# A gated cross block on eight cores: context staged with one scale per partition, x restored before it is turned

**Profiler page.** How to read it: one execution, slowest core, us unless ns; L and a number is a source line. 1 busy time by engine, 2 the same in 40 slices (tenths; PEclk the granted TensorE clock), 3 DMA queues, 4 the chain that set the end, 5 groups by cost and what they waited for, 6 DMA issues and landing times.

```text
span 83.5 us, 1228 instructions; the slowest of 8 cores (83.1 to 83.5 us)
## 1 busy us (share of the span) xinstructions
PE 63.8 (76%) x348; PEld 43.4 (52%) x348; DVE 68.0 (81%) x153; ACT 67.7 (81%) x110; POOL 48.7 (58%) x69
## 2 busy tenths in 40 slices
PE   0000297896699989979999999999899695997940
PEld 0000386692255446855547787664656484546920
DVE  2017997999995889899999989899998998888640
ACT  1669288899991999999999979997899999888200
POOL 4000499989993998995013007919999649933000
PEclk9999999999999999999999999999999999999999
DMA  0968999999999999999999100000000000000133
GB/s 0 289 149 255 332 345 294 318 361 365 357 314 330 330 349 365 365 310 338 326 357 365 51 0 0 0 0 8 0 0 0 0 0 0 0 0 4 48 114 97
DMA packets 3465, 14.89 MB, mean 178 GB/s; under 512 B 386, under 2 KB 1154, under 8 KB 1922
## 3 DMA queue, kind: packets, MB, share of 16 engines
q1 hardware_dynamic: 3312, 14.75, 53.2%
q10 hardware_dynamic: 146, 0.07, 0.3%
HBM read 14.29 MB, written 0.52 MB: 177 GB/s over the span
## 4 chain that ended last, share of the span: by engine, by line
PE 37%; ACT 20%; DVE 17%; POOL 9%; issue 7%; DMA 5%; SPq 0%; DVEq 0%; ACTq 0%
ACT ternary L473 12%; PE bank L1206 10%; POOL ctx_sb L372 9%; PE bank L1273 8%; PE bank L1162 6%; DMA x_sb<-own_dram 5%; PE bank L1133 3%; PE bank L1245 3%; PE bank L1238 3%; DVE cam L703 2%; ACT hi L559 2%; DVE lo L867 2%; DVE cols L758 2%; PE bank L1169 1%; PE bank L1260 1%
## 5 line engine op out<-in xcount | busy, mean ns | idle before, releaser
L473 ACT ACTIVATE ternary<-raw 128x2048 bf16<-128x2048 f32 (+1 forms) x12 | 19.4, 1620 | 0.0
L1206 PE MATMUL bank<-ternary,xqT 128*128 128x512 bf16 x64 | 15.3, 380 | 0.1
L390 POOL TENSOR_SCALAR ternary<-ternary 128x2048 bf16<-128x2048 int16 (+1 forms) x6 | 10.9, 1816 | 6.8 <-DVE ternary L796 4.7
L478 ACT ACTIVATE ternary<-raw,cols 128x2048 int16<-128x2048 f32 (+1 forms) x7 | 11.5, 1637 | 2.6 <-DVE cols L788 2.6
L1162 PE MATMUL bank<-ctx_sb,stage 128*128 128x512 f32 x16 | 8.1, 617 | 1.8 <-POOL ctx_sb L372 1.8
L385 POOL TENSOR_SCALAR ternary<-raw,cols 128x2048 int16<-128x2048 f32 x4 | 8.4, 2097 | 1.4 <-DVE cols L788 1.4
L1206 PEld LDWEIGHTS bank<-ternary,xqT 128*128 128x128 bf16 x64 | 5.9, 98 | 6.3 <-ACT stage L552 0.5
L1114 PE MATMUL bank<-ident,cam 128*128 128x128 f32 x2 | 0.9, 460 | 9.9 <-DVE cam L703 9.8
L1273 PE MATMUL bank<-ternary,raw 128*128 128x256 bf16 (+1 forms) x48 | 7.8, 307 | 0.8 <-ACT raw L573 0.8
L417 POOL TENSOR_TENSOR raw<-raw 128x512 f32<-128x512 f32 x4 | 6.9, 1741 | 1.8 <-DVE raw L889 1.8
L372 POOL TENSOR_SCALAR ctx_sb<-ctx_sb,cols 128x128 f32<-128x128 f32 x16 | 7.4, 482 | 0.2 <-DVE ctx_sb L748 0.2
(11 more groups left out here) (128 smaller groups left out, 166.5 us busy)
## 6 DMA issues: line engine op xcount, KB each, us to landing
raw<-w_gate_dram SPq DMA_DIRECT2D x4, 1024.0 KB, 13.3
raw<-w_up_dram SPq DMA_DIRECT2D x4, 1024.0 KB, 24.2
raw<-w_down_dram SPq DMA_DIRECT2D x4, 1024.0 KB, 32.5
ctx_sb<-own_dram SPq DMA_DIRECT2D x4, 256.0 KB, 6.4
x_sb<-own_dram SPq DMA_DIRECT2D x2, 256.0 KB, 3.9
out_dram<-x_sb SPq DMA_DIRECT2D x4, 128.0 KB, 2.4
ident<-identity_dram ACTq DMA_DIRECT2D x1, 64.0 KB, 3.5
had<-hadamard_dram SPq DMA_DIRECT2D x1, 64.0 KB, 6.8
```

Of the source, the lines that this page charges most:

```text
L390: pool.tensor_scalar(piece(ternary, m, i), piece(quotient, m, i), 1.0, -1.0, ALU.min, ALU.max).then_inc(ternary_done[m][i], 1)
L473: act.activation(share(ternary, m, i), share(raw, m, i), ACT.Abs, accum_out=wpart[:, SHARES * m + i:SHARES * m + i + 1]).then_inc(summed[" ...
L478: act.activation(piece(quotient, m, i), piece(raw, m, i), ACT.Copy, scale=winv[:, m:m + 1]).then_inc(rounded["scalar"][m], 1)
L1206: last = pe.matmul(dst[:, :], xqT[:, k, P * t:P * (t + 1)], ternary[:, m, at:at + D], start=(k == 0), stop=(k == KB - 1))
```

**Timings so far.**

| | before |
|---|---|
| median of three runs | 86.69 us |
| the profiled execution's own time | 85.35 us |
| its span, slowest core | 83.5 us (all cores 83.1 to 83.5) |
| TensorE busy | 63.8 us (76%) |
| VectorE busy | 68.0 us (81%) |
| ScalarE busy | 67.7 us (81%) |
| GpSimd busy | 48.7 us (58%) |
| DMA | 14.89 MB, mean 178 GB/s, nearly all in the first 45 us |

**Computes.**

```python
def quant_dequant_act_1x128(x):
    E, M, K = x.shape
    xb = x.reshape(E, M, K // BLK, BLK)
    amax = jnp.max(jnp.abs(xb), axis=-1, keepdims=True)
    safe = jnp.maximum(amax, ACT_EPS)
    q = (xb * (FP8_MAX / safe)).astype(jnp.float8_e4m3fn)
    return (q.astype(jnp.float32) * (safe / FP8_MAX)).reshape(E, M, K)

def quant_dequant_weight_128x128(w):
    E, N, K = w.shape
    wb = w.reshape(E, N // BLK, BLK, K // BLK, BLK)
    amax = jnp.max(jnp.abs(wb), axis=(2, 4), keepdims=True)
    ...

xq = quant_dequant_act_1x128(x)
wq = quant_dequant_weight_128x128(weight)
return jnp.einsum('emk,enk->emn', xq, wq)
...
def h_bitlinear(x, w):
    xq = act_quant(fwht(x))
    wq = weight_quant(w)
    return jnp.einsum('bsh,oh->bso', xq, wq)
gate = h_bitlinear(hidden_states, w_gate)
up = h_bitlinear(hidden_states, w_up)
return h_bitlinear(jax.nn.silu(gate) * up, w_down)
...
x = x + jnp.tanh(g_xattn[0]) * _L0_xattn_ref(_layernorm(x, axis=-1), ctx_2048)
x = x + jnp.tanh(g_ffn[0]) * _L0_ffn_ref(_layernorm(x, axis=-1), L0_ffn_w_gate, L0_ffn_w_up, L0_ffn_w_down)
```

**Patch.** The host lays the context out so that the 128 columns of one scale block lie over all four column blocks, in the partitions of one quarter: each partition of a block of 512 columns then has one scale. Scaling and restoring become one instruction of 512 columns instead of four of 128. The maxima are one column per block; they are turned by a product with the identity, reduced by quarters, and spread by a product of a 2-row operand. x is multiplied by its steps before it is turned, with its columns reordered in the write, and turned by plain transposes. The first tile's product with the context is made of sixteen products of 128 columns, the second's of four of 512. The maxima of the last quarter of the second rotation are kept in a PSUM bank. The lists of all engines, the bank table and the engines of some operations are set anew; the parts of the lists between those shown have some neighbours exchanged.

```diff
@@ -30,13 +30,13 @@
 CTX_SCALED_BY = ("act", "pool", "act", "pool")
-CTX_RESTORED_BY = ("pool", "pool", "pool", "pool")
-OUTPUT_BY = ("dve", "pool")
-LAST_BIT_BY = ("dve", "dve", "pool", "pool", "pool", "dve", "dve", "pool")
+CTX_RESTORED_BY = ("act", "pool", "pool", "pool")
+OUTPUT_BY = ("pool", "pool")
+LAST_BIT_BY = ("dve", "dve", "pool", "pool", "pool", "pool", "dve", "dve")
 Y_KEPT_BY = ("dve", "dve", "act", "act")
 CROSSED_BY = ("pool", "dve", "dve")
-Z_ROUNDED_BY = ("act", "act", "pool", "act", "act", "pool", "act", "act")
-Z_TURNED_KEPT_BY = ("act", "act", "act", "act", "act", "dve", "act", "act")
+Z_ROUNDED_BY = ("pool", "act", "pool", "act", "act", "act", "dve", "pool")
+Z_TURNED_KEPT_BY = ("act", "act", "act", "dve", "act", "act", "act", "act")
...
-        cam = sb("cam", [P, 2, P])
+        cam = sb("cam", [P, KB])
+        cleast = sb("cleast", [2, 2, P])
...
+        def by_rows(ap):
+            return ap.rearrange("p (j k r) -> p j k r", j=KB, k=KB)
...
-        xdiag = blocks(ternary[:, 2, 0:2 * T * KB * P].bitcast(F32))
+        xd = tiles(ternary[:, 2, 0:2 * XW].bitcast(F32), T)
+        ctx_blocks = tiles(ctx_sb[:, :], KB)
...
-            def x_diagonal(t):
-                pool.wait_ge(ident_loaded, 16)
-                pool.wait_ge(xstep_done, t + 1)
-                for k in range(KB * t, KB * (t + 1)):
-                    last = pool.tensor_scalar(xdiag[:, k, :], ident[:, :], xstep[:, k:k + 1], -1.0, ALU.mult, ALU.mult)
-                last.then_inc(xdiag_done, 1)
+            def x_dequantised(t):
+                pool.wait_ge(xq_done, t + 1)
+                for k in range(KB):
+                    at = D * t + P * k
+                    last = pool.tensor_scalar(by_rows(xd[:, t, :])[:, :, k, :], xv[:, at:at + P].rearrange("p (j r) -> p j r", j=KB),
+                                              xstep[:, KB * t + k:KB * t + k + 1], 1.0, ALU.mult, ALU.mult)
+                last.then_inc(xd_done[t], 1)
             def ctx_scaled(k):
+                own = slice(D * k, D * (k + 1))
                 pool.wait_ge(cscale_done, k // 2 + 1)
-                for n in range(KB):
-                    at = D * k + P * n
-                    last = pool.tensor_scalar(ctx_sb[:, at:at + P], ctx_sb[:, at:at + P], cscale[:, KB * k + n:KB * k + n + 1], 0.0,
-                                              ALU.mult, ALU.add)
-                last.then_inc(cv_pool, 1)
+                pool.tensor_scalar(ctx_sb[:, own], ctx_sb[:, own], cscale[:, k:k + 1], 0.0, ALU.mult, ALU.add).then_inc(cv_pool, 1)
             def ctx_dequantised(k):
+                own = slice(D * k, D * (k + 1))
                 pool.wait_ge(cq_done, k + 1)
-                for n in range(KB):
-                    at = D * k + P * n
-                    last = pool.tensor_scalar(ctx_sb[:, at:at + P], ctx_sb[:, at:at + P], cdq[:, KB * k + n:KB * k + n + 1], 0.0,
-                                              ALU.mult, ALU.add)
-                last.then_inc(cdq_pool, 1)
+                pool.tensor_scalar(ctx_sb[:, own], ctx_sb[:, own], cdq[:, k:k + 1], 0.0, ALU.mult, ALU.add).then_inc(cdq_pool, 1)
...
             first_rsqrt(0)
-            x_diagonal(0)
+            signed(7, 10, 2)
+            signed(4, 6, 1)
             signed(6, 10, 2)
-            signed(4, 6, 1)
             first_rsqrt(1)
             ctx_scaled(1)
-            x_diagonal(1)
             ctx_scaled(3)
-            ctx_dequantised(0)
+            x_dequantised(0)
             ctx_dequantised(1)
             ctx_dequantised(2)
-            signed(7, 10, 2)
             ctx_dequantised(3)
+            x_dequantised(1)
             signed(0, 4, 1)
+            first_output(0)
             w_round(0, 1)
             second_rsqrt(0)
             w_round(0, 2)
+            w_round(0, 3)
             second_rsqrt(1)
-            w_round(0, 3)
+            w_clamp(0, 2)
             w_clamp(0, 3)
-            w_clamp(0, 2)
-            w_clamp(1, 6)
+            first_output(1)
+            w_clamp(1, 5)
             cross(1)
-            first_output(1)
             last_bit(0, 1)
             last_bit(0, 3)
             w_round(2, 0)
             w_clamp(2, 0)
             round_z(2)
+            round_z(0)
             w_clamp(2, 2)
             w_clamp(2, 3)
             last_bit(1, 0)
-            last_bit(1, 3)
-            round_z(5)
+            last_bit(1, 2)
+            round_z(7)
...
                 act.wait_ge(cscale_done, k // 2 + 1)
-                for n in range(KB):
-                    at = D * k + P * n
-                    last = act.activation(ctx_u[k][:, P * n:P * (n + 1)], ctx_sb[:, at:at + P], ACT.Copy,
-                                          scale=cscale[:, KB * k + n:KB * k + n + 1])
-                last.then_inc(cv_act, 1)
+                act.activation(ctx_u[k], ctx_sb[:, D * k:D * (k + 1)], ACT.Copy, scale=cscale[:, k:k + 1]).then_inc(cv_act, 1)
...
                 act.wait_ge(cq_done, k + 1)
-                for n in range(KB):
-                    at = D * k + P * n
-                    last = act.activation(ctx_sb[:, at:at + P], ctx_sb[:, at:at + P], ACT.Copy,
-                                          scale=cdq[:, KB * k + n:KB * k + n + 1])
-                last.then_inc(cdq_act, 1)
+                act.activation(ctx_sb[:, own], ctx_sb[:, own], ACT.Copy, scale=cdq[:, k:k + 1]).then_inc(cdq_act, 1)
...
             first_total(0)
+            centred(0)
             first_total(1)
-            centred(0)
+            first_squares(0)
             centred(1)
             gates_limited()
-            first_squares(0)
             first_squares(1)
             x_scaled(0)
+            ctx_scaled(0)
             x_step(0)
-            ctx_scaled(0)
-            gates_kept()
             ctx_step(0)
             ctx_scaled(2)
             ctx_step(1)
             ctx_step(2)
+            x_scaled(1)
+            x_step(1)
             ctx_step(3)
-            x_scaled(1)
             keep_xT(0)
-            x_step(1)
+            ctx_dequantised(0)
             w_abs(0, 1)
+            gates_kept()
             w_abs(0, 2)
...
             magnitude(0, 2)
             magnitude(2, 1)
-            keep_zqT(3)
+            keep_zqT(2)
             magnitude(3, 1)
-            keep_zqT(2)
-            round_z(0)
             keep_zqT(1)
             keep_zqT(0)
             round_z(4)
-            round_z(6)
+            round_z(5)
             keep_zqT(4)
-            round_z(7)
             keep_zqT(6)
+            keep_zqT(5)
             keep_zqT(7)
...
                 dve.wait_ge(ctx_loaded[k], 16)
-                dve.tensor_reduce(cam[:, k // 2, KB * (k % 2):KB * (k % 2 + 1)], blocks(ctx_sb[:, D * k:D * (k + 1)]), AX_X, ALU.max,
+                dve.tensor_reduce(cam[:, k:k + 1], ctx_sb[:, D * k:D * (k + 1)], AX_X, ALU.max,
                                   apply_absolute_value=True).then_inc(cam_done, 1)
...
             def ctx_least(h):
-                one, own = slice(h, h + 1), slice(2 * KB * h, 2 * KB * (h + 1))
+                own = slice(KB * h, KB * (h + 1))
                 dve.wait_ge(camT_done, h + 1)
-                dve.tensor_reduce(cmax[:, one], tiny_camT[h], AX_X, ALU.max).then_inc(cmax_done, 1)
+                dve.tensor_reduce(cmax[0:2, own], tiny_camT[h].rearrange("p (k r) -> p k r", k=KB), AX_X, ALU.max).then_inc(cmax_done, 1)
                 dve.wait_ge(cmax_done, h + 1)
-                dve.tensor_scalar(cleast[:, one], cmax[:, one], 1e-6, 1.0 / E4M3_MAX, ALU.max, ALU.mult).then_inc(cleast_done, 1)
-                dve.wait_ge(cleast_done, h + 1)
-                dve.tensor_scalar(cdiag[:, own], ident[:, 0:2 * KB], cleast[:, one], None, ALU.mult).then_inc(cdiag_done, 1)
+                dve.tensor_scalar(cleast[:, h, :].rearrange("p (k r) -> p k r", k=KB), cmax[0:2, own].unsqueeze(2).to_broadcast([2, KB, P // KB]),
+                                  1e-6, 1.0 / E4M3_MAX, ALU.max, ALU.mult).then_inc(cleast_done, 1)
             def ctx_scale(h):
-                own = slice(2 * KB * h, 2 * KB * (h + 1))
+                own = slice(2 * h, 2 * (h + 1))
                 dve.wait_ge(cspread_done, h + 1)
-                dve.tensor_scalar(cdq[:, own], tiny_step[h], -1.0, None, ALU.mult)
+                dve.tensor_scalar(cdq[:, own], tiny_step[h], 1.0, None, ALU.mult)
                 dve.reciprocal(cscale[:, own], tiny_step[h]).then_inc(cscale_done, 1)
...
             first_mean(0)
             first_mean(1)
+            ctx_maximum(0)
+            first_variance(0)
             x_maximum(0)
-            x_maximum(1)
-            first_variance(0)
-            ctx_maximum(0)
-            first_variance(1)
             ctx_maximum(1)
             x_step(0)
             ctx_least(0)
             ctx_maximum(2)
+            ctx_scale(0)
             ctx_maximum(3)
-            ctx_scale(0)
+            first_variance(1)
+            x_maximum(1)
             ctx_least(1)
+            x_up(0)
+            ctx_scale(1)
```

(157 more changed lines are left out.)

22 lines of the change are left out of this document (11 added, 11 removed).

**Predicted.** It took GpSimd's restoring of the context in the first 30 us as the bound. Gains of 1.2 and 0.4 us, together 1.6 us, gave 83.75 us from profiled 85.35 or 85.1 from median 86.69; forecast 84.2 us, range 82.7 to 86.0 us.

**Outcome.** The edit cost 4.6% of the run time.

| | before | after |
|---|---|---|
| median | 86.17 us (4 runs, 85.33 to 87.61) | 89.19 us (4 runs, 88.96 to 89.49) |
| ratio of the undisturbed runs | 1 | 1.0465, 95% interval 1.0433 to 1.0497 |
| profiled execution's own time | 85.35 us | 89.49 us |
| spans of the eight cores | 83.1 to 83.5 us | 84.6 to 87.7 us |

The account below looks back on a forecast made before the run.

Parts of the forecast that it names:

- The last restore should end near 21.7 us and leave the path: GpSimd's restoring of the context's last block, one instruction of 0.69 us instead of four pieces, ends near 21.7 not 25.1 us.
- With x's codes placed earlier: Second tile's product with the context: placing x's codes earlier lets it start nearer to 24.8 us than 25.4 us.
- It starts near 25.4 us instead of 26.4 us: Second tile's product no longer queues behind the first's last block; with earlier x codes, the gain is 1.0 to 1.6 us.
- so I keep 1.2 us: Of 1.0 to 1.6 us gained, 1.2 us kept, as ScalarE's sums of the weights (3.78 us) are in the way.
- The stage after it is full on three engines and shifts as a whole: Stage behind the first 30 us and ScalarE's sums of the weights: full on three engines, it moves as one.
- Fewer roundings on ScalarE near the end give perhaps 0.4 us: End of the kernel: ScalarE has fewer roundings to do, a gain of perhaps 0.4 us.
- The case made for a slower result: GpSimd's rearranged x writes cost twice their row's time and TensorE waits near the end: 87.3 us; slower by over 2%, 0.09.

**Why the prediction was wrong.**

The forecast was 84.2 us, faster, from the kernel before's 86.69 us, with a range of 82.7 to 86.0 us; the change took 89.19 us, 4.65% more than the kernel before.

**The main cause.** The change made TensorE do critical work at its lower clock level. Its warm-up products (work whose result nothing uses) were moved ahead of the spread of the second context scales, and x's transposes now wait for GpSimd, so TensorE stood idle for 3.11 us shortly before the first tile's product. On the slowest core, core 7, sixteen passes of that product then took 3.78 us, where cores at the higher level took 2.05 us, and the first gate product started at 42.35 us instead of 37.98 us. Core 7 was 0.90 us behind core 5, which did these passes at the higher level, at x's first transposes, and 3.42 us behind it at the gate product: by that estimate 2.5 of the 4.4 us go with the level. With six throwaway products in the gap all eight cores took 2.05 us, and the ratio fell from 1.0465 to 1.0292 (1.0208 to 1.0375), though TensorE had more to do.

A second place is ahead of the first gate product: on core 3 waits of 0.46, 0.76 and 0.44 us, then a granted clock of 0.54 and 3.56 us instead of 1.89 us. The trace shows it on two cores of eight, and the mean clock of 0.98 that goes with it stood on 10 of 32 cores in four executions. Clamping the weights' quarters in the order in which TensorE uses them took the last wait away, and no core of 32 had that clock.

All three repairs at once (six throwaway products, this order, and the spread put back ahead of the warm-up products) gave 85.66 and 85.53 us against 85.19 us for the kernel before, so that most of the loss is these entries of the lists, and not the new staging. Two further executions of it took 87.13 and 89.83 us, with single cores behind and no trace of why: that the repairs hold in every execution is not shown.

The Trainium skill, in "TensorE: Matmul & The Clock Gate", section "The HAM clock gate", says that TensorE's default state is the throttled one, that activity releases it, and that the moment of release varies from run to run since the monitor's window runs free. The traces agree: with the same instructions the level rose near 22 us on cores 2 to 5 and only near 27 us on cores 1, 6 and 7. In the run that differs only in the order of two clamps, from about 35 us on, it was the other way round on three of them: core 1 did the sixteen passes in 2.05 us, cores 2 and 3 in 3.76 and 3.78 us.

**"The last restore should end near 21.7 us and leave the path": right in kind, mis-sized.** GpSimd's three restores of whole blocks took 0.69 to 1.07 us each, not 0.69 us throughout, and ended at 23.2 us on core 7 and at 22.2 to 22.8 us on the others. They are not on the chain. On core 7 1 us of that lateness came from VectorE, which had the context's last codes at 22.0 us instead of 21.0 us.

**"With x's codes placed earlier", the second tile's product starts "nearer to 24.8 us": wrong.** This is the step that failed first. It read VectorE's list and not TensorE's: x's codes stand behind the second scales, whose spread now waits for eight passes of warm-up (2.08 us), and VectorE stood idle for 1.15 us. With the spread alone put back ahead of the warm-up products the kernel took 88.34 us, ratio 1.0322 (1.0216 to 1.0429).

**"It starts near 25.4 us instead of 26.4 us": wrong in the changed kernel.** The second tile's product started at 29.02 us on core 7 and at 26.1 to 26.4 us on cores 2 to 5. The prediction priced TensorE's work with rows at the higher level and never asked at which level it would be done; a lower level is a term that it put at nothing.

**ScalarE's sums of the weights "are in the way", "so I keep 1.2 us" of 1.0 to 1.6 us: the obstacle was right and the amount too large.** In the kernel with all three repairs the second product starts at 24.9 to 25.5 us (mean 25.2) against 25.5 to 26.3 us before (mean 25.8), but the first gate product at 37.5 us in the mean against 37.8 us. So 0.7 us were won, and 0.4 us of them were gone 12 us later, behind ScalarE's sums of the weights. The 0.7 us could have been more: on core 0 the second tile's x was turned by 23.6 us, but ScalarE copied it only at 24.51 us, behind a sum that had waited 0.65 us for the gate weights' transfer.

**"The stage after it is full on three engines and shifts as a whole": right**, and it carried the loss to the end. From the first gate product to the end of the span it is 45.35 us on core 7 after and 45.5 us on core 3 before; the two cores with the lower level in that product took 47.1 and 47.4 us, the others 45.2 to 46.0 us.

**"Fewer roundings on ScalarE near the end give perhaps 0.4 us": wrong**; the first two of those numbers leave 0.15 us.

**The case made for a slower result named the wrong mechanism.** It priced GpSimd's rearranged writes of x at twice their row's time, and waits of TensorE near the end. The second tile's four pieces took 1.41 us, as four pieces of the context did before, the first's 1.92 us, and nothing was lost near the end.

**What stays open.** First, how long TensorE has to work, and how densely, before its level rises. The length of the idle stretch doesn't order the runs: with the spread alone put back it was 1.10 us, and three cores were still low past 25 us, while the kernel before without four of its warm-up products, idle for 2.15 to 2.26 us, was up by 23.6 us on all cores and took 85.56 us (ratio 1.0004, 0.9964 to 1.0044). There a low level is also hidden, as GpSimd takes about as long for two blocks (4.0 us) as TensorE did mostly at the lower level (3.1 us). Nor do the three short waits always let the level fall: with all repairs one core had 0.42, 1.10 and 0.24 us of them and stayed up. Cutting the product into pieces isn't what keeps the level low: with the pieces as well that kernel was up by 23.2 us on all cores and took 85.46 us, ratio 1.0051 (1.0020 to 1.0081). The clamp order alone gave 1.0399 (1.0315 to 1.0482) against 1.0465, so its own share of the time isn't separated from none. And the two long executions of the kernel with all repairs have no cause.

**What to carry to other kernels.**

When a wait of another engine leaves the path, ask at which clock level TensorE will do the work that takes its place: compare the time of one pass in neighbouring rows and on all cores, not the clock column alone. Here warm-up products belonged directly ahead of the critical product and behind the small product that another engine waits for; and pieces that TensorE needs first must be finished first, since a wait of half a microsecond can cost more than itself (0.44 us of waiting, then 1.67 us more in the product). On several cores the slowest counts, so an event on a third of the cores is paid in nearly every run.

**What the runs showed of the hardware.**

- The granted clock of the profile read 1.00 from 24 to 28 us on core 7, where passes of 128 columns took 0.24 us instead of 0.13 us. At the first gate product it did show the fall (0.54 in a stretch of 2 us).
- Six throwaway products in TensorE's idle stretch made the changed kernel about 1.7% faster (ratio 1.0465 to 1.0292).
- With the same instructions up to about 35 us, core 1 did sixteen passes in 3.78 us in one run and in 2.05 us in another; three of eight cores in the first and five in the second were at the lower level nearly throughout them (3.68 to 3.78 us).
- At the higher level eight f32 passes of 128 columns and two of 512 columns cost about the same, 1.06 and 1.02 us.
- GpSimd took 0.69 to 1.07 us for one instruction on 128x512 f32, and 1.41 us for four on 128x128 writing in rows; writing rearranged the four took 1.41 us for one tile and 1.92 us for the other.
